# First attention layer: softmax scaling on GpSimd ahead of the transposes, output products in column halves

### Which function is being tuned?

```python
q, k, v = (split_heads(x @ w) for w in (w_q, w_k, w_v))
attn = jnp.einsum('bnqd,bnkd->bnqk', q, k) * HEAD_DIM ** (-0.5)
attn = jax.nn.softmax(attn, axis=-1)
o = jnp.einsum('bnqk,bnkd->bnqd', attn, v)
y = merge_heads(o) @ w_proj + b_proj + x      # then two layer norms
```

### What does the change do?

GpSimd multiplies the probabilities of each group with the reciprocal row sums, in two pieces of four heads, before TensorE transposes them; VectorE only makes the reciprocals. In the output products the values are the stationary operand, 64 columns wide, and the transposed probabilities the moving one; even heads write partitions 0 to 63 of the bank and odd heads 64 to 127, so that the output comes out transposed and its four transposes are gone. The second group's transposes and copies move to the start of the following half. The assignment of PSUM banks changes with that, and waits on the reciprocals in the second layer count on from the first.

```diff
+            def a_scale(s, g, par):
+
+                if par == 0:
+                    pool.wait_ge(inv_sum_ready[g], s.times(1, 1))
+                heads = slice(4 * par, 4 * par + 4)
+                nc.gpsimd.tensor_tensor(probs[:, g, heads, 0:T], probs[:, g, heads, 0:T], inv_sum[:, g, heads].unsqueeze(2)
+                                        .broadcast_to([128, 4, T]), ALU.mult).then_inc(p_scaled[g], 1)
+
+            a_spread_rows, a_scale = staged(a_spread_rows), staged(a_scale)
...
                 a_biases(h(0))
                 a_rsqrt(h(-2), BACK)
                 a_rsqrt(h(-1), FRONT)
+                a_scale(h(0), 0, 0)
+                a_scale(h(0), 0, 1)
                 a_rsqrt(h(-1), MIDDLE)
                 ctx_norm(h(0))
                 x1_norm_of_v(h(-1))
                 a_keep(h(-2))
                 a_spread_rows(h(-4))
+                a_scale(h(0), 1, 0)
+                a_scale(h(0), 1, 1)
...
                 a_qk_copy(h(0), 2)
+                a_p_copy(h(-1), 1)
                 a_x_turned(h(1))
                 ctx_side(h(0))
-                a_o_copy(h(-1))
                 route_exp(h(-3))
                 a_ctx_turned(h(1))
                 a_qk_copy(h(1), 0)
                 a_exps(h(0), 0, 0)
                 a_exps(h(0), 0, 1)
                 a_v_copy(h(0))
-                a_p_copy(h(0), 0)
                 a_exps(h(0), 1, 0)
                 ctx_norm_row(h(-1))
+                a_p_copy(h(0), 0)
                 a_exps(h(0), 1, 1)
                 a_qk_copy(h(1), 3)
                 x2_turned(h(-2))
+                a_o_copy(h(0))
                 x1_turned(h(-1))
                 a_qk_copy(h(1), 1)
                 x1_side(h(-1))
-                a_p_copy(h(0), 1)
...
-            def a_outputs(s, g):
+            def a_inverses(s, g):
 
                 for par in range(2):
                     taken(dve, AQ, f"S{g}{par}", s)
-                links_inv[g](dve, s, nc.vector.reciprocal(inv_sum[:, g, :], row_sum[:, g, :]))
-                b = read(dve, AQ, f"O{g}", s)
-                done = nc.vector.tensor_tensor(
-                    o[:, 0, g * BANK:(g + 1) * BANK].rearrange("p (j a d) -> p j a d", j=4, a=2),
-                    b[:, :].rearrange("p (j a d) -> p j a d", j=4, a=2),
-                    inv_sum[:, g, :].rearrange("p (a j) -> p j a", a=2).unsqueeze(3).broadcast_to([128, 4, 2, HD]),
-                    ALU.mult)
-                drained(AQ, f"O{g}", done)
+                nc.vector.reciprocal(inv_sum[:, g, :], row_sum[:, g, :]).then_inc(inv_sum_ready[g], 1)
...
                 a_choose(h(-3), 9)
-                a_p_copy(h(0), 0)
+                a_inverses(h(0), 0)
                 a_list_rows(h(-4), 1)
                 y_norm(h(-1))
                 a_choose(h(-3), 10)
+                a_p_copy(h(0), 0)
                 x1_norm(h(-1))
-                a_outputs(h(0), 0)
                 a_choose(h(-3), 11)
                 a_list_rows(h(-4), 2)
                 a_choose(h(-3), 12)
@@ -1276,7 +1281,7 @@
                 ctx_norm2(h(0))
                 a_v_copy(h(0))
                 x1_norm2(h(-1))
-                a_p_copy(h(0), 1)
+                a_inverses(h(0), 1)
                 a_list_rows(h(-4), 4)
...
             def a_p_turn(s, g, par):
 
-                b = fill(pe, AQ, f"P{g}{par}", s, [f"S{g}{par}"])
+                pe.wait_ge(p_scaled[g], s.times(2, par + 1))
+                b = fill(pe, AQ, f"P{g}{par}", s)
                 for j in range(4):
                     done = turn(b[:, j * T:(j + 1) * T], probs[:, g, par * 4 + j, 0:T], 128)
                 filled(AQ, f"P{g}{par}", done)
 
             def a_outputs(s, g):
-                b = fill(pe, AQ, f"O{g}", s, [f"P{g}0", f"P{g}1", f"v{g}"])
+                b = fill(pe, AQ, f"OT{g}", s, [f"P{g}0", f"P{g}1", f"v{g}"])
                 for h in range(UNIT):
-                    done = nc.tensor.matmul(b[:, h * HD:(h + 1) * HD], pT[:, g, h % 2, (h // 2) * T:(h // 2 + 1) * T],
-                                            v[:, s.parity, (UNIT * g + h) * HD:(UNIT * g + h + 1) * HD], start=True, stop=True)
-                filled(AQ, f"O{g}", done)
-
-            def a_o_turn(s, g):
-                b = fill(pe, AQ, f"OT{g}", s, [f"O{g}"])
-                for c in range(4):
-                    done = turn(b[:, c * T:(c + 1) * T], o[:, 0, (4 * g + c) * 128:(4 * g + c + 1) * 128], 128)
+                    done = nc.tensor.matmul(b[HD * (h % 2):HD * (h % 2) + HD, (h // 2) * T:(h // 2 + 1) * T],
+                                            v[:, s.parity, (UNIT * g + h) * HD:(UNIT * g + h + 1) * HD],
+                                            pT[:, g, h % 2, (h // 2) * T:(h // 2 + 1) * T], start=True, stop=True)
                 filled(AQ, f"OT{g}", done)
...
-                a_outputs(h(-1), 1)
+                a_p_turn(h(-1), 1, 0)
+                a_p_turn(h(-1), 1, 1)
                 a_x_turn(h(1))
-                a_o_turn(h(-1), 0)
                 ctx_side(h(0))
                 a_ctx_turn(h(1))
                 a_qk(h(1), 0)
-                a_o_turn(h(-1), 1)
+                a_outputs(h(-1), 1)
                 a_scores(h(0), 1)
                 a_project(h(-1))
                 a_v(h(0), 0)
                 places(h(-4), AQ, a_chosen, SOFTMAX + CHOOSING)
-                a_p_turn(h(0), 0, 0)
-                a_p_turn(h(0), 0, 1)
                 a_qk(h(1), 2)
                 ctx_norm_row(h(-1))
                 a_qk(h(1), 3)
+                a_p_turn(h(0), 0, 0)
+                a_p_turn(h(0), 0, 1)
                 a_qk(h(1), 1)
                 x2_turn(h(-2))
                 a_outputs(h(0), 0)
@@ -1954,8 +1955,6 @@
                 a_v(h(0), 1)
                 x1_side(h(-1))
                 ctx_norm2(h(0))
-                a_p_turn(h(0), 1, 0)
-                a_p_turn(h(0), 1, 1)
                 dots(h(-1))
                 a_route(h(-2))
                 a_scores(h(1), 0)
```

More of the change, by code:

```diff
@@ L356, in build @@
         a_links_stats = [Links(sem(f"dve_a_stats{n}"), 1) for n in range(3)]
-        links_inv = [Links(sem(f"dve_inv{g}"), 1) for g in range(2)]
+        p_scaled = [sem(f"p_scaled{g}") for g in range(2)]
         links_y, links_cos = Links(sem("dve_y"), 3), Links(sem("dve_cos"), 3)
@@ L413, in build @@
         SETUP = BankUse([0] * BANKS, ["wvT", "wtT", "b1T"], 1)
-        A_ORDER = [(4, "O1", -1), (0, "xT", 1), (5, "OT0", -1), (2, "tT", 0), (3, "cT", 1), (0, "qk0", 1),
[4 rows of a table removed]
+        A_ORDER = [(4, "P10", -1), (5, "P11", -1), (0, "xT", 1), (2, "tT", 0), (3, "cT", 1), (0, "qk0", 1),
[4 rows of a table added]
         AQ = Skewed(SETUP.after, A_ORDER, 2, -4)
@@ L656, in a_spread_rows @@
                                                  staged_x[:, s.parity, 0, 0:D], None).then_inc(rows_spread[s.parity], 16)
-            a_spread_rows = staged(a_spread_rows)
+            def a_scale(s, g, par):
[5 more added lines that the diff above has]
+            a_spread_rows, a_scale = staged(a_spread_rows), staged(a_scale)
             a_rsqrt, a_biases, ctx_norm = staged(a_rsqrt), staged(a_biases), staged(ctx_norm)
@@ L710, in null_probs @@
             def null_probs(s, g):
-                pool.wait_ge(inv_sum_ready[g], s.times(1, 1))
+                pool.wait_ge(inv_sum_ready[g], s.times(1, B + 1))
                 nc.gpsimd.tensor_tensor(null_p[:, s.parity, 16 * g:16 * g + 16].rearrange("p (j a n) -> p j a n", j=4, a=2),
@@ L1170, in a_route_logits @@
                 copy(AQ, "L", s, logits[:, s.times(1), :], lambda b: b[:, 0:E])
-            a_maxima, a_neg_top, a_p_copy, a_outputs = map(staged, (a_maxima, a_neg_top, a_p_copy, a_outputs))
+            a_maxima, a_neg_top, a_p_copy, a_inverses = map(staged, (a_maxima, a_neg_top, a_p_copy, a_inverses))
             a_o_copy, a_v_copy, ctx_norm2, ctx_norm_columns = map(staged, (a_o_copy, a_v_copy, ctx_norm2, ctx_norm_columns))
@@ L1253, in a_half @@
                 a_choose(h(-3), 3)
+                a_o_copy(h(-1))
                 a_maxima(h(0), 1, 0)
@@ L1484, in outputs @@
                 nc.vector.reciprocal(inv_sum[:, g, :], row_sum[:, g, :]).then_inc(inv_sum_ready[g], 1)
-                dve.wait_ge(inv_sum_ready[g], s.times(1, 1))
+                dve.wait_ge(inv_sum_ready[g], s.times(1, B + 1))
                 b = read(dve, DQ, f"O{g}", s)
@@ L1918, in _ @@
             a_x_turn, a_ctx_turn, a_qk, a_v, ctx_side, ctx_norm2 = map(staged, (a_x_turn, a_ctx_turn, a_qk, a_v, ctx_side, ctx_norm2))
-            ctx_norm_row, a_scores, a_p_turn, a_outputs, a_o_turn = map(staged, (ctx_norm_row, a_scores, a_p_turn, a_outputs, a_o_turn))
+            ctx_norm_row, a_scores, a_p_turn, a_outputs = map(staged, (ctx_norm_row, a_scores, a_p_turn, a_outputs))
             a_project, x1_turn, x1_side, dots = map(staged, (a_project, x1_turn, x1_side, dots))
```

### Where does the old version spend its time?

One profiled execution on the slowest core, in us unless ns is written; L12 is line 12 of the kernel. 1 busy time (PEld: TensorE's weight loads), 2 busy tenths in 40 slices (PEclk: granted clock), 3 DMA queues, 4 the chain that ended last, 5 costly groups with the idle time before them and its releaser, 6 DMA issues.

```text
span 2124.4 us, 51058 instructions
## 1 busy us (share of the span) xinstructions
PE 1866.3 (88%) x14101; PEld 1553.3 (73%) x14102; DVE 1567.9 (74%) x4995; ACT 1234.8 (58%) x4663; POOL 930.5 (44%) x1664
## 2 busy tenths in 40 slices
PE   3999999999995669999999999999999999769980
PEld 3888888888884637877787777877778778646660
DVE  1677777777777248987897878888888887566666
ACT  2666666666662246876776767776777776412220
POOL 1233333333334054554554546455464543246662
PEclk9999999999997869998998989898998988679995
DMA  6200000000000140000000000000000000011114
GB/s 206 39 13 11 14 14 12 11 14 14 10 11 23 46 133 11 12 12 12 15 8 14 11 11 15 8 14 9 14 15 8 14 6 6 7 47 50 50 46 120
DMA packets 76643, 58.79 MB, mean 28 GB/s; under 512 B 20928, under 2 KB 68192, under 8 KB 76256
## 3 DMA queue, kind: packets, MB, share of 16 engines
q1 hardware_dynamic: 55280, 33.11, 5.7%
q0 software_dynamic: 8448, 17.35, 3.5%
q10 hardware_dynamic: 12784, 6.94, 1.1%
HBM read 35.83 MB, written 19.44 MB: 26 GB/s over the span
## 4 chain that ended last, share of the span: by engine, by line
PE 40%; DVE 10%; issue 8%; POOL 1%; DMA 1%; DVEq 1%; ACT 1%; ACTq 0%; POOLq 0%; SPq 0%
PE bank L1804 10%; PE bank L2029 6%; PE bank L2119 6%; PE bank L2072 3%; PE bank L2228 3%; PE bank L2240 3%; PE bank L2086 3%; PE bank L2104 2%; PE bank L2050 2%; DVE probs L1466 2%; DVE pT L1074 1%; DVE a_wp L1409 1%; DVE a_wk L1409 1%; PE bank L2087 1%; ACT probs L947 1%
## 5 line engine op out<-in xcount | busy, mean ns | idle before, releaser
L947 ACT ACTIVATE probs<-probs,neg_top 128x130 f32<-128x130 f32 (+1 forms) x1024 | 397.1, 398 | 3.9 <-DVE neg_top L1460 3.8
L1804 PE MATMUL bank<-ident,probs 128*128 128x128 f32 x1624 | 247.4, 287 | 36.6 <-issue 18.5
L1804 PEld LDWEIGHTS bank<-ident,probs 128*128 128x128 f32 x1624 | 201.4, 151 | 78.2 <-issue 65.2
L1074 DVE COPY pT<-bank 128x512 f32<-128x512 f32 (+2 forms) x272 | 155.2, 571 | 75.2 <-PE bank L1804 74.6
L842 ACT ACTIVATE probs<-bank,neg_top 128x128 f32<-128x128 f32 x512 | 181.2, 384 | 35.9 <-DVE neg_top L1096 35.9
L947 ACT ACTIVATION_READ_ACCUMULATOR probs<-probs,neg_top 128x1 f32 x1024 | 201.2, 197 | 0.0
L830 ACT ACTIVATE pT<-bank 128x512 f32<-128x512 f32 x192 | 114.4, 596 | 146.1 <-PE bank L1804 143.2
L679 POOL TENSOR_TENSOR d_var_eps<-d_mean_var,eps 128x1 f32<-128x1 f32 x128 | 24.1, 189 | 397.7 <-DVE d_mean_var L1361 397.7
L701 POOL TENSOR_TENSOR r_norm<-norm,minus_half 128x32 f32<-128x32 f32 x32 | 173.9, 5435 | 29.5 <-DVE norm L1403 29.5
L1804 PEld LDWEIGHTS bank<-ident,o 128*128 128x128 f32 x832 | 99.0, 143 | 79.1 <-issue 56.9
L1804 PE MATMUL bank<-ident,o 128*128 128x128 f32 x832 | 137.3, 283 | 21.2 <-issue 15.0
(11 more groups left out here) (340 smaller groups left out, 5254.6 us busy)
## 6 DMA issues: line engine op xcount, KB each, us to landing
f_w<-in_L_ffn_W SPq DMA_DIRECT2D x32, 256.0 KB, 5.7
probs<-lists SPq DMA_DIRECT2D x72, 64.5 KB
f_w<-results_of ACTq DMA_DIRECT2D x16, 256.0 KB, 3.6
ctx_in<-in_ctx SPq DMA_DIRECT2D x64, 48.0 KB, 1.7
xin<-in_x SPq DMA_DIRECT2D x32, 64.0 KB
rows_in<-t_b SPq DMA_DIRECT2D x1, 2048.0 KB, 13.1
xin<-X SPq DMA_DIRECT2D x32, 64.0 KB
t_b<-in_L_ffn_b SPq DMA_DIRECT2D x1, 2048.0 KB
```

The lines of the kernel that those rows point to most:

```text
L947: done = nc.scalar.activation(probs[:, unit % 2, k, first:], sims[:, unit % 2, k, first:], ACT.Exp, scale=scale, bias=neg_top[:, unit, k:k ...
L1074: drained(use, name, nc.vector.tensor_copy(out, src(b)))
L1804: return nc.tensor.transpose(out, src, ident[0:k, 0:k])
```

### How long did it take before?

| what | before |
|---|---|
| time, median of three runs | 2133.73 us |
| the profiled execution's own time | 2126.18 us |
| its span | 2124.4 us |
| TensorE (PE) busy | 1866.3 us, 88% |
| VectorE (DVE) busy | 1567.9 us, 74% |
| ScalarE (ACT) busy | 1234.8 us, 58% |
| GpSimd (POOL) busy | 930.5 us, 44% |
| 300 to 500 us, in the first layer's loop: PE / DVE / ACT / POOL busy | 197.97 / 153.00 / 127.25 / 73.14 us |
| granted TensorE clock there | 1.00 |

### Did it help?

Run time went up by 8.5%.

| what | before | after |
|---|---|---|
| time, median | 2129.20 us (10 runs) | 2309.04 us (9 runs) |
| ratio, 95% interval | | 1.0847, 1.0826 to 1.0869 |
| the profiled execution's span | 2124.4 us | 2315.3 us |
| first layer, first to last matmul that makes values | 46.3 to 653.2 us: 606.9 us | 45.1 to 868.1 us: 823.0 us |
| one half of its loop, mean (20 and 15 starts of the transposed context norm between 250 and 650 us) | 19.52 us | 27.31 us |

The kernel is slower by 8.5%. The first layer lost 216 us, and the second, in which no instruction was changed but for the counts in some waits, gained 35 us. Between the two, where the experts work, another 12 us were lost (191.1 to 203.2 us).

A forecast was written before the change was run, and what follows sets the result against it. TensorE was taken to bound the first layer's loop (198 of 200 us busy). 2.7 us more in 28 halves, 2.8 us less in each of the first four: +64 us, perhaps 10 for the clock; 2208 us, range 2160 to 2262.

The forecast's parts named there:

- TensorE saves 2.8 us of work a half: First layer's loop, both groups: overlapping output products in column halves and four dropped transposes save about 2.8 us a half.
- GpSimd's time would fit and its order wouldn't: GpSimd's busy time goes from about 7 to 11 us a half; the second group's scaling stands last, behind indirect DMAs.
- a ring: First layer's loop: transposes, TensorE's work to the dots, v_norm, indirect DMAs, scaling, next transposes; 4.5 us wait each half.
- the dots would wait 0.5 us for ScalarE: First layer's loop: the dots lose the transposes ahead of them and wait about 0.5 us for ScalarE.
- the second piece of the scaling would hold TensorE for another 0.5 us: Second group's scaling: its second piece, ready 1.04 us after the first, holds TensorE some 0.5 us more.
- 4.5 + 0.5 + 0.5 - 2.8 = 2.7 us a half: Ring wait, second piece and dots' wait, less TensorE's saving: 2.7 us added in each of 28 halves with a spreading.
- Idle time: TensorE's waits in a first-layer half: 4.5 us for scaling, 0.5 us for its second piece, 0.5 us for the dots.
- The granted clock: A lower clock for a TensorE that now idles may add 10 us to the kernel.
- The saving: TensorE's work in the first layer's loop: about 2.8 us less a half for both groups.
- The first four halves: First layer's halves without a spreading: 2.8 us less in each.

The follow-up runs named there:

- both orders mended: Changed kernel with GpSimd's second-group scalings ahead of t_norm, v_norm and the spreading, and VectorE making that group's reciprocals earlier: 2119.36 us, ratio 0.9943.

### Why the direction was right and the size was not

The main cause: the changed kernel took 2309 us against 2129 us because GpSimd's scalings of the second group of heads stand behind two indirect DMAs in its order, so that TensorE, which was 99% busy, waits up to 4.6 us in each half of the first layer's loop and then works at 1.2 GHz for some 4 us. With these scalings moved ahead of the indirect DMAs and nothing else touched, the kernel took 2185.4 us: 124 us came back. With the scalings one piece further ahead and their reciprocals ahead on VectorE as well, it took 2119.4 us: 190 us came back.

- That TensorE saves 2.8 us of work a half, by overlapping output products and by dropping four transposes a group: right for the instructions themselves. At full clock the eight products of a group took 1.09 us where 2.00 us stood and 1.16 us were foretold from the scores' row halves. From their start to that of the next instruction they took 1.84 and 1.74 us before and 1.02 us after, and four transposes took 0.52 and 0.53 us: 2.6 us a half in all, at full clock. (The first group's products, which the changed kernel makes while the clock is low, took 1.77 us.) The Trainium skill, page "TensorE: Matmul & The Clock Gate", section "Part 3: Packing small matmuls — row/col tiling", puts the span of column tiles, for tiles of 32 columns, within some 5 ns of that of row tiles; with halves of 64 the 1.09 and 1.16 us agree with it.
- That GpSimd's time would fit and its order wouldn't, and that TensorE would wait 4.5 us in a ring from the transposes over the dots (the products behind the cosines), v_norm and the indirect DMAs to the next transposes: right. The wait was 4.57 us. With scalings of one column in place of 128 it still was up to 3.8 us and the kernel at 2208 us, so most of the wait comes from the place and not from the work.
- That the dots would wait 0.5 us for ScalarE: right, 0.47 us. That the second piece of the scaling would hold TensorE for another 0.5 us: no wait of its own shows in the changed kernel, where the eight transposes run together at half clock; with TensorE kept busy and at full clock it was 0.43 us.
- The step that failed is the sum, "4.5 + 0.5 + 0.5 - 2.8 = 2.7 us a half": the half grew by 7.8 us (19.52 to 27.31). The windows from 300 to 600 us (length, then busy time and number of PE, PEld, DVE, ACT and POOL, then PEclk, DMA share, GB/s) show what the terms came to. Before, after, and with the second group's scalings ahead of the indirect DMAs:

```profile
300.00:600.00 300.00, 296.89 (x2488) 256.20 (x2489) 229.87 (x903) 190.47 (x780) 110.45 (x230) 1.00 0.04 12
```

```profile
300.00:600.00 300.00, 227.53 (x1702) 180.65 (x1702) 166.90 (x631) 140.12 (x562) 124.90 (x211) 0.85 0.03 9
```

```profile
300.00:600.00 300.00, 242.77 (x2093) 189.91 (x2094) 212.28 (x772) 171.85 (x688) 154.55 (x259) 1.00 0.04 11
```

In a half of 19.52, 27.31 and 22.17 us TensorE is busy for 19.3, 20.7 and 17.9 us and idle for 0.2, 6.6 and 4.2 us. So three terms were wrong:

1. Idle time, foretold at 5.5 us, grew by 6.4 us. The first group's transposes had moved directly ahead of the products for q and k that use the same bank as one of them, so that TensorE waits 1.0 us a half for VectorE's copy, and another 0.2 to 0.6 us for GpSimd's scalings. This was never priced.
2. The granted clock, put at "10 us" for the whole kernel, 0.3 us a half. At full clock the changed work keeps TensorE busy for 17.9 to 18.1 us a half (with the scalings moved, and with the wait filled), in the changed kernel for 20.7 us: some 2.7 us a half are the clock. With TensorE kept busy by 30 idle transposes in the wait, the granted clock was 0.98 to 1.00 and the kernel took 2257.8 us, 51 us less than without them, at least five times the term.
3. The saving, put at 2.8 us. At full clock TensorE's busy time fell by 1.2 to 1.4 us only (from 19.3 us). The likely reason is that each wait also ends a run of overlapping instructions: eight transposes took 1.09 us in one run, and in two lots of four, with a wait between them, 0.66 and 0.65 us. Some five or six waits a half, at 0.2 us each, would make the missing 1.3 us; that is an estimate, and no run took it apart.

- The first four halves, which have no spreading, were put at 2.8 us less each. They took 7.1 us more in all (from the first to the fifth start of GpSimd's t_norm 74.9 us before, 82.0 us after), with waits of some 1 us for scalings and for the copy. So the change costs time without the indirect DMAs too.
- Nothing in the prediction spoke of the second layer, which gained 35 us (1009.0 to 974.4). That hid part of the first layer's 216 us. VectorE's program had become shorter ahead of the second layer's loop, and VectorE stopped waiting for instructions there. With 32 memsets that shift the same code, the kernel before took 2081.5 us.

So the change is worse than the ratio of 1.085 says: against the kernel before with its code shifted it is 11% slower (2309.0 against 2081.5 us). With both orders mended it seems faster than the kernel before (2119.4 against 2130.2 us beside it), but that is the place of code: it is about 1.8% slower than the shifted kernel before (2081.5 us), and with its own code shifted back it took 2163.0 us, 1.4% over the kernel before. Its half is 20.52 us, 1.0 us longer than before, though 2.6 to 2.8 us of instructions went. TensorE is idle for 2.5 us of it: 1.0 us for the copy of the first group, 0.5 us for the dots' operand, about 1 us for scalings and ahead of output products. Some 1.3 us more are no wait; the granted clock, 0.99 on average, still fell in some halves (22.3 us where others took 20.7 us), which makes 0.3 us of it. Whether another order of TensorE's pieces would keep the gain was not tried.

### What carries over to other kernels?

When work moves to an idle engine, don't compare its busy time with the half: follow its list in order from the moved instruction up to the last wait on the engine that needs the result, and see whether that closes a ring. A stall on a saturated TensorE costs more than its length, since the clock falls in it and comes back late; price it from rows at both clocks. Before a change of code is credited with a gain in a loop that it doesn't touch, look at the instruction queues on the page, and shift the code of the kernel before to get a fair base.

### What did the runs show of the hardware that was not expected?

Instruction fetch. In the kernel before VectorE was idle 29.4 us ahead of the operation at the head of its loop in the second layer, nearly all of it in 11 waits of 2.6 to 2.8 us, with 93 packets of instructions on queue q14; 32 more memsets ahead of the loop made it 1.2 us and 39 packets, and took 48 us off the kernel. The Trainium skill, page "Runtime: NRT & Kernel Launch", section "Instruction fetch mechanics", says that a taken branch to code outside the two resident pages has to wait for a DMA of that page; the packets and the waits that came and went together in four kernels agree, though no run shows the pages themselves.

VectorE beside GpSimd. A product of two SBUF operands took VectorE 293 ns in the kernel before and 1019 ns in the changed one, where it runs during the first group's scalings; with scalings of one column it took 300 ns. Means of this line in the lines view, 300 to 600 us, before:

```profile
L1138 DVE TENSOR_TENSOR y<-y,a_gamma 128x128 f32<-128x128 f32 x15 | 4.4, 293 | 0.5
```

After:

```profile
L1143 DVE TENSOR_TENSOR y<-y,a_gamma 128x128 f32<-128x128 f32 x11 | 11.2, 1019 | 0.4
```

With scalings of one column:

```profile
L1143 DVE TENSOR_TENSOR y<-y,a_gamma 128x128 f32<-128x128 f32 x13 | 3.9, 300 | 0.4
```

The Trainium skill, page "SBUF — State Buffer", section "Who interferes with whom", says that a VectorE instruction with two SBUF inputs contends with a GpSimd instruction that reads SBUF, and that one blocks the other; 1019 ns is about one scaling of 1059 ns, which agrees. The operation behind it, the sum with x_beta, shows both cases within the changed kernel. It took 1.01 us where it fell beside GpSimd's scalings (426.97 to 429.13 us) and 0.29 us where it came after them (399.07 to 401.11 us):

```profile
428.27 1.01 DVE L1144 TENSOR_TENSOR y<-y,x_beta 128x128 f32<-128x128 f32 x1
```

```profile
401.29 0.29 DVE L1144 TENSOR_TENSOR y<-y,x_beta 128x128 f32<-128x128 f32 x1
```

The operations with an operand in PSUM (y from its bank, 292 ns before and after) never ran beside a scaling there, so they say nothing of this.

The clock. At half clock eight transposes of probabilities took about twice their time (2.11 us against 1.09 us). The clock also fell after the smaller waits of 0.42 and 1.14 us around 402 us, though not in the kernel with 30 idle transposes, which has nearly the same waits (0.34 and 1.21 us) and a granted clock of 0.98 to 1.00 between 300 and 600 us, nor with the second group's scalings ahead of the indirect DMAs (0.42 and 1.14 us, granted clock 1.00). Why it fell in one and not in the others stays open.
